# Criss-cross attention on eight cores: another order of work in the row stage

## What was changed

On TensorE, from the third group on, all eight products of the high halves come ahead of the four of the low halves; in the third group, three idle products stand ahead of them and two between. The scores of group 0 come one turn earlier, right behind the projection of group 1, and from group 21 (`LATE`, before 19) each group's scores come one turn earlier. On VectorE the queries are copied first in each turn instead of behind the splits and maxima, those of group 0 one turn earlier. On ScalarE the keys of groups 0 and 1 are copied ahead of the cast and all others at the end of the turn, and the exponentials stay four groups behind until group 19, then three.

```diff
@@ -73,7 +73,7 @@
     PADS = 6 + XC
     FIRST = 2
     BIAS = GR // 3
-    LATE = GR - 5
+    LATE = GR - 3
     EARLY = GC - 6
     FIRST_W_V = GC - KC
     assert FIRST <= XA
@@ -467,14 +467,27 @@
                 pe.wait_ge(kq_kept, g - len(A_KQ) + 1)
                 pe.wait_ge(q_rows_made, g - len(A_KQ) + 1)
             kq_bank = bank[A_KQ[g % len(A_KQ)]][:, 0:TOK]
-            for k in range(KC):
-                wait_hi(pe, g, k)
-                nc.tensor.matmul(kq_bank, w_kq[0][:, k, :], xa_hi[g % HL][:, k, :], start=k == 0, stop=False)
-                if g == 0 and k == 0:
-                    pe.wait_ge(w_kq_lo_made, 1)
-                nc.tensor.matmul(kq_bank, w_kq[1][:, k, :], xa_hi[g % HL][:, k, :], start=False, stop=False)
-                wait_lo(pe, g, k)
-                last = nc.tensor.matmul(kq_bank, w_kq[0][:, k, :], xa_lo[g % HL][:, k, :], start=False, stop=k == KC - 1)
+            if g < FIRST:
+                for k in range(KC):
+                    wait_hi(pe, g, k)
+                    nc.tensor.matmul(kq_bank, w_kq[0][:, k, :], xa_hi[g % HL][:, k, :], start=k == 0, stop=False)
+                    if g == 0 and k == 0:
+                        pe.wait_ge(w_kq_lo_made, 1)
+                    nc.tensor.matmul(kq_bank, w_kq[1][:, k, :], xa_hi[g % HL][:, k, :], start=False, stop=False)
+                    wait_lo(pe, g, k)
+                    last = nc.tensor.matmul(kq_bank, w_kq[0][:, k, :], xa_lo[g % HL][:, k, :], start=False, stop=k == KC - 1)
+            else:
+                if g == FIRST:
+                    stay_warm(3, IDLE_A)
+                for k in range(KC):
+                    wait_hi(pe, g, k)
+                    nc.tensor.matmul(kq_bank, w_kq[0][:, k, :], xa_hi[g % HL][:, k, :], start=k == 0, stop=False)
+                    nc.tensor.matmul(kq_bank, w_kq[1][:, k, :], xa_hi[g % HL][:, k, :], start=False, stop=False)
+                if g == FIRST:
+                    stay_warm(2, IDLE_A)
+                for k in range(KC):
+                    wait_lo(pe, g, k)
+                    last = nc.tensor.matmul(kq_bank, w_kq[0][:, k, :], xa_lo[g % HL][:, k, :], start=False, stop=k == KC - 1)
             last.then_inc(kq_made, 1)
 
         def score_rows(g):
@@ -490,7 +503,8 @@
         pe.wait_ge(idle_made, 1)
         stay_warm(9, IDLE_A)
         pe.wait_ge(w_kq_hi_made, 1)
-        pipeline(GR, [(0, project_kq), (-2, score_rows)])
+        pipeline(GR, [(0, project_kq), (-1, within(score_rows, 0, 1)), (-2, within(score_rows, 1, LATE)),
+                      (-1, within(score_rows, LATE, GR))])
 
 
         def score_cols(i):
@@ -643,9 +657,8 @@
             last.then_inc(row_exps_made, 1)
 
 
-        pipeline(GR, [(0, within(keep_kq, 0, 1)), (2, split_high), (0, within(keep_kq, GR - 3, GR)), (-4, within(exp_rows, 0, LATE - 2)),
-                      (-3, within(exp_rows, LATE - 2, LATE)),
-                      (0, within(keep_kq, 1, GR - 3)), (-2, within(exp_rows, LATE, GR))])
+        pipeline(GR, [(0, within(keep_kq, 0, FIRST)), (2, split_high), (-4, within(exp_rows, 0, LATE - 2)),
+                      (-3, within(exp_rows, LATE - 2, GR)), (0, within(keep_kq, FIRST, GR))])
 
 
         def keep_col(i, s):
@@ -755,8 +768,8 @@
             nc.vector.tensor_scalar(q_rows[g % QR][:, :], bank[A_KQ[g % len(A_KQ)]][D:P, 0:TOK], bias_kq[D:P, :], None,
                                     ALU.add).then_inc(q_rows_made, 1)
 
-        pipeline(GR, [(2, within(split_high, FIRST, GR)), (2, split_low), (-3, within(max_rows, 0, LATE)), (-1, move_q_rows),
-                      (-2, within(max_rows, LATE, GR)), (0, scale_bias)])
+        pipeline(GR, [(0, within(move_q_rows, 0, 1)), (-1, within(move_q_rows, 1, GR)), (2, within(split_high, FIRST, GR)),
+                      (2, split_low), (-3, within(max_rows, 0, LATE)), (-2, within(max_rows, LATE, GR)), (0, scale_bias)])
 
 
         def mask_cols(i):
```

## The program it belongs to

```python
q, k, v = x @ Wq + bq, x @ Wk + bk, x @ Wv + bv        # x (8, 96, 96, 512); q, k of 64 channels, v of 512
sv = einsum('bhwc,bgwc->bhwg', q, k)                   # along the column, own position masked with -1e30
sh = einsum('bhwc,bhuc->bhwu', q, k)                   # along the row
a = softmax(concatenate([where(eye, -1e30, sv), sh], -1))
y = einsum(a[..., :96], v) + einsum(a[..., 96:], v)    # values of the column, values of the row
return y * gamma + x
```

## The kernel as it stood

| What | Value |
| --- | --- |
| Median of the timed runs | 513.12 us |
| The profiled execution, its own time | 511.54 us |
| Span of its slowest core | 509.6 us |
| TensorE busy over the span | 496.1 us (97%) |
| VectorE, ScalarE, GpSimd busy | 312.6, 208.4, 115.1 us |
| 10 to 20 us: TensorE busy, granted clock | 6.54 us, 0.81 |
| 20 to 40 us: TensorE busy, granted clock | 19.98 us, 0.84 |
| 60 to 80 us: TensorE, VectorE, ScalarE busy | 20.00, 18.81, 17.36 us |
| 80 to 90, 90 to 100 us: TensorE busy | 9.13, 8.21 us |

### Profiler output for the unedited kernel

How to read it: one execution, slowest core, us unless ns; L and a number is a source line. 1 busy time by engine, 2 the same in 40 slices (tenths; PEclk the granted TensorE clock), 3 DMA queues, 4 the chain that set the end, 5 groups by cost and what they waited for, 6 DMA issues and landing times.

```text
span 509.6 us, 11513 instructions; the slowest of 8 cores (506.7 to 509.6 us)
## 1 busy us (share of the span) xinstructions
PE 496.1 (97%) x3575; PEld 478.7 (94%) x3575; DVE 312.6 (61%) x525; ACT 208.4 (41%) x605; POOL 115.1 (23%) x133
## 2 busy tenths in 40 slices
PE   7799999889999999999999999999999999999997
PEld 3688888689999999999999999999999999999997
DVE  3789997778777776565555555444455555554452
ACT  4388897778788888621111111111111111111110
POOL 5456574744434420200000000000000000000000
PEclk9699999999999999999999999999999999999999
DMA  8999875636656659686766766766766766676333
GB/s 214 333 294 298 253 230 194 183 111 172 180 167 173 181 158 239 171 244 206 213 211 209 206 205 204 213 206 207 202 208 202 204 212 216 203 206 199 150 125 123
DMA packets 39752, 103.51 MB, mean 203 GB/s; under 512 B 5648, under 2 KB 11792, under 8 KB 39696
## 3 DMA queue, kind: packets, MB, share of 16 engines
q1 hardware_dynamic: 39696, 102.78, 67.3%
HBM read 80.35 MB, written 22.41 MB: 202 GB/s over the span
## 4 chain that ended last, share of the span: by engine, by line
PE 90%; DMA 3%; DVE 3%; issue 2%; SPq 1%; ACT 1%; DVEq 0%; ACTq 0%
PE bank L587 17%; PE bank L534 14%; PE bank L606 13%; PE bank L607 13%; PE bank L611 13%; PE bank L486 4%; PE bank L472 4%; PE bank L477 3%; PE bank L457 3%; PE bank L475 3%; PE bank L504 3%; DMA xa<-xt 2%; DMA xc<-x 1%; DVE p_cols L770 0%; DVE xa_lo L728 0%
## 5 line engine op out<-in xcount | busy, mean ns | idle before, releaser
L606 PE MATMUL bank<-mix_hi,w_v_hi 128*128 128x384 f32 x384 | 131.5, 342 | 0.0
L607 PE MATMUL bank<-mix_hi,w_v_lo 128*128 128x384 f32 x384 | 129.2, 336 | 0.0
L900 DVE SCALAR_TENSOR_TENSOR xo<-bank,bias_out,xo 128x384 f32<-128x384 f32 x96 | 59.0, 616 | 112.6 <-PE bank L611 110.8
L694 ACT COPY pt_rows<-bank 96x384 f32<-96x384 f32 x24 | 11.4, 475 | 219.4 <-PE bank L457 219.4
L534 PE MATMUL bank<-pt_cols,xc 128*128 128x96 f32 x768 | 91.4, 275 | 0.9 <-DMA xc<-x 0.4
L534 PEld LDWEIGHTS bank<-pt_cols,xc 128*128 128x128 f32 x768 | 88.4, 192 | 1.4 <-issue 1.3
L587 PEld LDWEIGHTS bank<-pt_rows,xr 96*128 96x128 f32 x768 | 88.9, 192 | 0.0
L587 PE MATMUL bank<-pt_rows,xr 96*128 96x96 f32 x768 | 88.9, 274 | 0.0
L611 PE MATMUL bank<-mix_lo,w_v_hi 128*128 128x384 f32 x384 | 82.3, 335 | 0.0
L447 POOL TENSOR_TENSOR e_in<-e_in,factor_t 96x384 f32<-96x384 f32 x24 | 19.9, 831 | 262.9 <-DMA e_in<-row_exps 243.4
L607 PEld LDWEIGHTS bank<-mix_hi,w_v_lo 128*128 128x128 f32 x384 | 72.2, 188 | 0.0
(11 more groups left out here) (64 smaller groups left out, 551.3 us busy)
## 6 DMA issues: line engine op xcount, KB each, us to landing
xc<-x SPq DMA_DIRECT2D x96, 192.0 KB, 2.9
xr<-x SPq DMA_DIRECT2D x96, 192.0 KB, 5.2
xo<-xt SPq DMA_DIRECT2D x24, 768.0 KB, 6.5
out<-xo SPq DMA_DIRECT2D x23, 768.0 KB, 4.1
xa<-xt SPq DMA_DIRECT2D x22, 768.0 KB, 8.4
row_exps<-e_rows SPq DMA_DIRECT2D x24, 144.0 KB, 4.8
e_in<-row_exps SPq DMA_DIRECT2D x24, 144.0 KB, 4.1
xa<-xt SPq DMA_DIRECT2D x8, 192.0 KB, 5.0
```

What stands on the lines that cost most here:

```text
L606: nc.tensor.matmul(y, w_v[0][:, k, cols], mix_hi[g % 2][:, k, :], start=k == 0, stop=False)
L607: nc.tensor.matmul(y, w_v[1][:, k, cols], mix_hi[g % 2][:, k, :], start=False, stop=False)
L900: nc.vector.scalar_tensor_tensor(xo[g % 2][:, m, :], bank[C_Y[n % len(C_Y)]][:, 0:TOK], bias_out[:, m:m + 1], xo[g % 2][:, m, :], ALU.add, ...
```

## Timing with the edit

Change in run time: -0.25%.

The changed kernel takes 510.86 us (median), beside 512.18 us for the kernel before; the ratio is 0.9975, 95% interval 0.9966 to 0.9984. I had forecast 507.6 us. All ratios leave out executions in a slower state, in which one half of the chip showed a lower clock or the time was over 1.5% above the kernel's fastest.

A forecast was written before the change was run, and what follows sets the result against it. The prediction took TensorE, at 3.13 us a group, to bound the stretch where the change acts. From 513.1 us it took 4.5 us for the start and 1 us for the end: 507.6 us, range 504.5 to 511.5 us.

The forecast's parts named there:

- TensorE set the pace of the row stage: Where the change acts, TensorE sets the pace: 3.13 us a group, busy 20.00 of 20 us, VectorE 18.81 of 20 us.
- The size of the start: Early groups on TensorE: with two stalls mostly filled, the fifth group starts near 21.5 us instead of 27.22 us.
- The start's gain carries to the end, 4.5 us: From the fifth group on, 4.5 us of the 5.7 us won are kept, as VectorE gives back part.
- The end's term of 1 us: End of the row stage: last casts no longer stand behind doubled exponentials and waits for queries go; counted as 1 us.
- ScalarE's leftover exponentials: At the end, four groups of exponentials left to ScalarE set the first column exponentials, which before ended at 95.5 us.
- the waits for queries: At the end of the row stage, the wait of 0.87 us for queries and a like one behind it should go.
- VectorE behind GpSimd in every group: Rival: VectorE's low half takes 2.06 us instead of 1.23 us, 20 groups add 16 us, about 524 us; given little chance.

The follow-up runs named there:

- run 3: No run label: in "TensorE had only run 3 us behind VectorE", "run" is a verb and 3 us is the distance.

## Afterwards

### Why the prediction was wrong

**TensorE set the pace of the row stage: wrong, and this is the step that failed.** I took 3.13 us a group on TensorE and 20.00 of 20 us busy for the bound, and VectorE's 18.81 of 20 us for "nearly as full". So I let an earlier start of TensorE carry through the stage. But VectorE runs one turn of low half, maxima, queries and high half in 3.10 us without a gap, and it stood ahead of TensorE: it ended its low half of the twenty-third of the 24 groups at 78.14 us, and TensorE came to that group at 81.26 us. With four of twelve products per group left out, 15 us of TensorE's work, VectorE ended this low half at 78.56 us and the last row exponentials ended at 93.21 us instead of 93.10 us (means of the eight cores). With VectorE's maxima shortened from 0.55 to 0.22 us on top of that, the two came at 73.93 and 88.89 us. In the change itself, VectorE's low halves of the fifth and the twenty-third group ended at 22.24 and 78.23 us, beside 22.08 and 78.14 us before. TensorE had only run 3 us behind VectorE; the change closed this gap, and could do no more.

**The size of the start: a good two fifths of it was one core.** I forecast the fifth group at 21.5 us instead of 27.22 us; it came at 22.09 us in the profiled core, 0.6 us late. As a mechanism that held: with idle products in two stalls the clock was 1.00 from 20 to 40 us, where it had been 0.84. But 27.22 us was the latest of eight cores; their mean was 24.84 us, and 21.70 us after. At the twenty-third group the lead was 2.7 us on average (81.26 to 78.56 us), not 4.5 us.

**The start's gain carries to the end, 4.5 us: wrong.** Putting the old start back while keeping the rest of the change gave 511.76 us, ratio 0.9978, the same as the whole change with 0.9975. The lead turned into waits: between 80 and 93 us TensorE waited 2.8 us instead of 1.7 us (mean of the cores). With the new order of the last groups these waits form a ring. The scores of the twenty-second group wait 1.8 us for the exponentials that free their bank, the keys of the last two groups are copied behind exponentials, these wait for maxima behind the queries on VectorE, and the last queries wait for those keys, which were copied at 88.0 us on average in the changed kernel and at 87.9 us in the kernel before. When the scores of the twenty-second group were put behind the last projection, this projection began 2.7 us earlier and the last keys came at 87.9 us all the same; TensorE's waits from 80 to 93 us grew from 2.7 us to 3.7 us (core 3). And idle TensorE costs more than its idle time. With the new start and the old order at the end the granted clock over 84 to 96 us was 0.74 (0.91 in the kernel before, means of the cores), the first product of the column mixing came at 101.21 us instead of 99.82 us, and the kernel took 512.74 us, ratio 0.9992. With nine idle products ahead of its last two groups of scores the clock stayed at 1.00, this product came 1.9 us earlier, and the ratio was 0.9961. The Trainium skill ("TensorE: Matmul & The Clock Gate", section "What's actually happening") says that a gate sets TensorE's clock by how busy it has been recently; the two runs agree.

**The end's term of 1 us: near in size, in part by luck, and half right in its reason.** The last cast starts 3.0 us earlier (77.57 instead of 80.56 us), as no doubled exponentials stand ahead of it. I had said that ScalarE's leftover exponentials would set the end; they are a part: with one instruction instead of four for the last seven groups, about 5 us less work, the last ended 1.55 us earlier, and much of the rest went into waits for maxima. Of the earlier cast, 0.4 us reached the end of the row exponentials and 0.8 us the column mixing, both within the scatter between executions. I had said too that the waits for queries would go; one of 1.8 us for exponentials and one of 0.4 to 2.0 us for queries, by core, stand in their place.

**VectorE behind GpSimd in every group: it did not come about, as I had said.** The low half stayed at 1.23 us, with GpSimd's starting 0.1 us behind it and taking 2.27 us. The Trainium skill ("SBUF — State Buffer", section "SBUF: two separate sides") says that where VectorE reads two inputs from SBUF and GpSimd reads it too, whichever starts first holds their shared port for the whole instruction; the trace agrees, for where GpSimd's came first, at 59.61 us of the kernel before, it took 1.29 us and VectorE's 2.06 us.

**The main cause of the measured outcome.** The row stage was paced by VectorE, and at its end by ScalarE and the chain through it, so the early start of TensorE (2.7 us) ended in TensorE's own waits and their fallen clock and brought nothing measurable (0.9978 without it, 0.9975 with it). What remains, 1.3 us, came with the rest of the change, the new order of the last groups and the queries first on VectorE. With the old order of the last groups, and the start and the queries as changed, the ratio was 0.9992. How those 1.3 us divide between queries first, scores and key copies stays open; the kernels with only the scores of the twenty-second group (0.9987) or only the key copies (0.9971) put back in the old order don't separate clearly from the whole. Nor is it shown that the 1.3 us are a shorter way through the kernel. With the old start put back, the mean core took 508.5 us (508.7 us before), and it was the slowest core's distance from that mean that fell, from 2.5 to 1.6 us.

### What to carry to other kernels

An engine at 100% busy is not the bound if another one does its turn without a gap and stands ahead of it: look at which of the two is ahead with its turns. Take work away from the suspected bound before you speed up its start; one such run would have told that little of the lead could reach the end. Read a start-up stall from all cores, not from the slowest. And fill the waits of TensorE in a seam before you judge two orders of work, because its clock fell behind them here and can hide which order is better. With the key copies alone put back ahead of the exponentials, ScalarE waited 3.7 us for a last projection at the lower clock, and the order could not show what it was worth.

### What was not expected of the hardware

With the new start and the old order at the end, TensorE waited 3.1 to 3.9 us in all between 80 and 93 us, never more than 1.8 us at a time. A granted clock of 0.50 followed in every core for a part of the seam, and nine idle products there brought the next stage forward by 1.9 us, though the last keys came no earlier. A kernel with 15 us less of TensorE's work was slower by 0.58%; its clock was down at 20 to 30 us (0.50 to 0.77), in the seam, and in one core once more at 200 to 300 us (0.93), and which of these cost the time stays open. And eight cores with the same program differed by 4.2 us (79.41 to 83.64 us) in when TensorE reached the twenty-third group before the change, and by 2.3 us after it.
